# Router logits and values from one matmul a token tile, with the second normalisation folded into the value weights

## Chip, cores and metric

The kernel runs on one core of a Trainium2 chip, as one program with five instruction streams: TensorE (PE in the rows; PEld is its weight loads), VectorE (DVE), ScalarE (ACT), GpSimd (POOL) and SyncE (SP), which issues every DMA. The metric is device microseconds of one execution, as the median of several runs. Times inside the kernel come from one profiled execution and count from its first instruction.

## What is computed

Four sequences of 1024 tokens, 128 channels. The tokens are normalised once (`xn`). An attention block normalises them again, with weights `ln_w` and `ln_b`, and has 16 heads of 8 channels. Beside it a mixture of 8 experts works on `xn`, with the two best experts of each token weighted by a softmax. The result is `x + s * g`.

```python
xn = _layernorm(x)
# attention on xn
zn = (xn - mu) / jnp.sqrt(var + 1e-05) * ln_w + ln_b
q, k, v = heads_of(zn @ W_qkv + b_qkv)
attn = softmax(einsum('bhqd,bhkd->bhqk', q, k) / sqrt(8))
s = xn + einsum('bhqk,bhkd->bhqd', attn, v) @ W_proj + b_proj
# experts on xn
logits = xn @ Wr + br                        # 8 experts, best two kept
h = gelu(einsum('td,edh->eth', xn, W1) + b1) # hidden 512
out = einsum('etd,te->td', einsum('eth,ehd->etd', h, W2) + b2, weights)
g = silu(out)
x = x + s * g
```

## The kernel before, in words

**Stages.** The 4096 tokens are cut into 8 groups of 512 (`g`), each of 4 token tiles of 128 (`t`). First an expert phase runs over the groups, then an attention phase over 32 pairs of heads with 8 key tiles each: 256 blocks (`n`). Between them the attention needs, for each pair, the row maxima of its scores; those are computed in 32 units a pair, one matmul of 512 columns and one VectorE maximum each. In the kernel before, the 320 units of the first 10 pairs are computed within the expert phase (`EARLY`, L950 on TensorE, L1268 on VectorE), the other 704 within the attention blocks (L964; L1238 and L1242), three a block from block 2.

**Order of the work.** The order is written out by hand. Each group of experts is 32 slots; each engine has a plan of what it does in slot `s`, and `run_slots` issues the plans one slot after the other. In slot `s` of group `g`, TensorE issues in this order: what is left of the group before, the early units due in it (`EARLY_AT`), a step of `pre(g + 1)`, the up-projection of hidden chunk `s` (L912 to L914) and the down-projection of chunk `s - 3` (L928 or L933 to L936). VectorE takes its early maxima first in each slot. An engine that waits for a semaphore holds everything behind it in its own stream.

**`pre(g)`** prepares a group while the group before it is in the experts: moments (VectorE), the inverse roots (GpSimd, L631 and L643), `normalise` (L736), transposes `t1` to bank 5 (L859), copies to `xnT` and `xh` (L745, L746), `logits` (L874: four matmuls of 8 columns, `xnT` as weights, in two instructions each), `router_top` (L1121 to L1130), `z_scale` (L760), transposes `t2` to bank 4 (L866), `z_t` (L753), `qk` (L883, L884), `w_t` (L889), and last `v` (L895: four matmuls of 128 columns with `znT` as weights) with `values` on VectorE (L1172). Queries and keys are split into three bf16 parts by ScalarE (L770, L772), GpSimd (`rest` L594, `third` L601) and VectorE (`second` L1161). Group 0 has its `pre` ahead of the expert phase (`prepare_first`), together with the first expert weights, which ScalarE rounds (`weights_hi`, L730) and VectorE takes the rest of (`weights_lo`, L279).

**Row maxima on their way.** When a pair's 32 units are done, VectorE takes the smaller of the halves (`half_min`), GpSimd splits it into three bf16 parts (`neg_parts`, L615 to L621), VectorE turns them (`max_turn`, L1258), SP stores them (L428) and loads them as rows of the pair's queries (L436). There are two buffers for the turned maxima: `max_turn(p)` waits until the store of pair `p - 2` has landed. SP's stream fixes when a store is issued: pairs 2 and 3, for example, come after the last broadcast of expert weights of group 4 (`spread_w`).

**Attention block.** Four score matmuls (L986), three row maxima units (L964) and eight value instructions of the block two before (L1007) on TensorE; two exponentials of 1024 columns on ScalarE (L837). From block 243 (`ENDS_FROM`) on, the output projections and turns of the first six groups run beside (L1035, L1049, L1318 to L1334).

## Time and profile before

| What | us |
|---|---|
| median of 3 runs (1047.73 to 1049.97) | 1049.87 |
| the profiled execution, own time | 1048.33 |
| its span, first to last instruction | 1046.5 |
| group 0 prepared, up to its fifth chunk | 25.8 |
| experts of group 0 (28 slots left of it) | 48.3 |
| experts of groups 1 to 6, 32 slots each | 60.4, 61.6, 61.5, 65.3, 61.1, 62.2 |
| experts of group 7 (no `pre` beside it) | 57.5 |
| attention and the end | 542.9 |

The rows stand in the section below. A row of the time line gives the start, the length, the engine, the line, what is written and read, the shape and the count, and in brackets how long the engine stood idle before and what ended that. TensorE's matmuls are pipelined and their ends are modelled; how long TensorE is taken up is read from one start to the next, best from the starts of its weight loads.

### The profile page before, as it was taken

Reading aid. Unit: us, or ns where it says so; the run is one execution under the profiler, and the core shown is the slowest. Engines: PE = TensorE matmul, PEld = TensorE weight load, DVE = VectorE, ACT = ScalarE, POOL = GpSimd, SP = SyncE. Lnnn points to the kernel's source line nnn. Section 1 sums busy time; section 2 is a strip of 40 time slices with the busy share of each in tenths; the row PEclk is TensorE's granted clock in tenths of the full one; section 3 lists DMA queues with packets and bytes.
Section 4 is the critical chain, followed back from the end, with each engine's and each line's share of the span. In section 5 each row is a group of like instructions: output and inputs, shape, how many; then the busy total and the mean of one; then the engine's idle time right before and its main releaser. Section 6 shows DMA issues by size and latency. Waiting matters only on the chain.

```text
span 1046.5 us, 16996 instructions
## 1 busy us (share of the span) xinstructions
PE 1012.1 (97%) x5832; PEld 445.2 (43%) x5865; DVE 836.6 (80%) x1288; ACT 859.8 (82%) x1158; POOL 349.2 (33%) x432
## 2 busy tenths in 40 slices
PE   5999999999999999999999999999999999999997
PEld 3676666666666666666222222222222222222122
DVE  4667878888868788876699989999999999999733
ACT  6877667666756757666899999999999999999984
POOL 5786666656556575645201100001000010000100
PEclk9999999999999999999999999999999999999998
DMA  6432322415122141322412122121221212212113
GB/s 192 132 109 64 95 63 58 101 31 143 31 78 76 38 130 37 106 44 71 114 42 66 46 57 59 41 65 47 57 59 41 68 45 57 59 41 56 27 25 86
DMA packets 102955, 72.11 MB, mean 69 GB/s; under 512 B 25737, under 2 KB 87878, under 8 KB 102870
## 3 DMA queue, kind: packets, MB, share of 16 engines
q1 hardware_dynamic: 102870, 71.04, 26.2%
q8 instruction: 46, 0.75, 0.3%
q14 instruction: 39, 0.32, 0.1%
HBM read 53.12 MB, written 15.59 MB: 66 GB/s over the span
## 4 chain that ended last, share of the span: by engine, by line
PE 32%; ACT 17%; issue 3%; DVE 0%; POOL 0%; ACTq 0%; DVEq 0%; POOLq 0%
ACT p_ring L837 16%; PE psum L1007 15%; PE psum L986 10%; PE psum L964 6%; PE psum L1035 1%; PE psum L1049 0%; ACT o_sb L828 0%; DVE y L1318 0%; POOL h_lo L661 0%; PE psum L1041 0%; PE psum L928 0%; DVE y L1327 0%; DVE x_out L1334 0%; PE psum L1016 0%; ACT msa_t L845 0%
## 5 line engine op out<-in xcount | busy, mean ns | idle before, releaser
L837 ACT ACTIVATE p_ring<-psum 128x1024 f32<-128x1024 f32 x512 | 493.9, 1030 | 24.8 <-PE psum L986 16.6
L1238 DVE TENSOR_REDUCE neg_max_half<-psum 128x2 f32<-128x1024 f32 x235 | 288.2, 1227 | 47.5 <-PE psum L964 36.7
L1268 DVE TENSOR_REDUCE neg_max_half<-psum 128x1 f32<-128x512 f32 x320 | 209.7, 685 | 77.4 <-PE psum L950 62.4
L1007 PE MATMUL psum<-p_ring,v_sb 128*9 128x512 f32 x2048 | 268.4, 596 | 0.2 <-ACT o_sb L828 0.2
L799 ACT ACTIVATE h_hi<-psum,cols 128x512 fp32r<-128x512 f32 x192 | 132.6, 690 | 123.2 <-PE psum L914 122.6
L661 POOL TENSOR_TENSOR h_lo<-h_split,h_hi 128x512 fp32r<-128x512 f32 x128 | 165.7, 1297 | 158.0 <-ACT h_split L802 158.0
L986 PE MATMUL psum<-q_stack,k_stack 51*128 51x512 bf16 x1024 | 199.0, 386 | 8.0 <-ACT p_ring L837 6.9
L986 PEld LDWEIGHTS psum<-q_stack,k_stack 51*128 51x128 bf16 x1024 | 49.1, 93 | 313.4 <-ACT p_ring L837 301.2
L964 PE MATMUL psum<-k_max_stack,q_max_stack 48*128 48x512 bf16 x704 | 178.5, 379 | 0.0
L1242 DVE TENSOR_REDUCE neg_max_half<-psum 128x1 f32<-128x512 f32 x234 | 157.3, 672 | 0.0
L615 POOL CAST neg_max_parts<-neg_max_rest 128x16 bf16<-128x16 f32 x32 | 7.2, 225 | 445.7 <-DVE neg_max_rest L1251 445.4
L912 PE MATMUL psum<-xn_t_hi,w_lo 128*128 128x512 f32 x256 | 144.2, 563 | 0.4 <-ACT h_split L802 0.3
L802 ACT ACTIVATE h_split<-psum,cols 128x512 f32<-128x512 f32 x192 | 131.8, 686 | 0.0
L950 PE MATMUL psum<-k_max_stack,q_max_stack 128*128 128x512 bf16 x287 | 96.9, 385 | 5.6 <-DVE neg_max_half L1268 4.8
L914 PE MATMUL psum<-xn_t_lo,w_hi 128*128 128x512 f32 x256 | 101.5, 396 | 0.0
L913 PE MATMUL psum<-xn_t_hi,w_hi 128*128 128x512 f32 x256 | 101.3, 396 | 0.0
L936 PE MATMUL psum<-h_lo,w_hi 128*128 128x512 f32 x192 | 76.5, 399 | 1.4 <-POOL h_lo L661 1.4
L933 PE MATMUL psum<-h_hi,w_lo 128*128 128x512 f32 x192 | 76.0, 396 | 0.0
L934 PE MATMUL psum<-h_hi,w_hi 128*128 128x512 f32 x192 | 75.3, 392 | 0.0
L652 POOL TENSOR_TENSOR acc<-acc,prod 128x512 f32<-128x512 f32 x48 | 63.5, 1324 | 15.6 <-DVE prod L1203 15.5
L1007 PEld LDWEIGHTS psum<-p_ring,v_sb 128*9 128x9 f32 x2048 | 31.3, 88 | 83.0 <-issue 79.8
L928 PE MATMUL psum<-h_full,w_full 128*128 128x512 f32 x128 | 65.3, 591 | 0.0
(117 smaller groups left out, 959.2 us busy)
## 6 DMA issues: line engine op xcount, KB each, us to landing
expert_w_bc<-expert_w_dram SPq DMA_DIRECT2D x64, 256.0 KB, 5.0
k_rows_dram<-qk_parts SPq DMA_DIRECT2D x24, 256.0 KB, 2.8
q_max_stack<-q_rows_dram SPq DMA_DIRECT2D x64, 96.0 KB, 2.5
k_max_stack<-k_rows_dram SPq DMA_DIRECT2D x64, 96.0 KB, 2.5
q_stack<-q_rows_dram SPq DMA_DIRECT2D x64, 96.0 KB, 2.5
k_stack<-k_rows_dram SPq DMA_DIRECT2D x64, 96.0 KB, 2.5
q_rows_dram<-qk_parts SPq DMA_DIRECT2D x8, 384.0 KB, 2.6
xz<-in_L_attn_z_dram SPq DMA_DIRECT2D x8, 256.0 KB, 4.4
```

Source lines behind the costliest of these rows:

```text
L661: pool.tensor_tensor(hl[:, (g * HS + j) % HR, :], h32[:, (g * HS + j) % FR, :], hh[:, (g * HS + j) % HR, :].bitcast(F32), ALU.subtract)\
L799: act.activation(hh[:, (g * HS + j) % HR, :], up, ACT.Gelu, bias=col(C_B1 + i))\
L802: act.activation(h32[:, (g * HS + j) % FR, :], up, ACT.Gelu, bias=col(C_B1 + i))\
L837: act.activation(p_sb[:, n % PR, a, :, :].rearrange("p h t -> p (h t)"), scores_bank[s % 2], ACT.Exp, scale=SCALE).then_inc(S("P"), 1)
L912: pe.matmul(o, w1l[:, e, ws], G(xh, g), start=True, stop=False)
L914: pe.matmul(o, w1h[:, e, ws], G(xl, g), start=False, stop=True).then_inc(S("h"), 1)
L964: pe.matmul(max_bank(u)[:, :], q_m[rows, p % 2, t * P:(t + 1) * P], k_m[rows, p % 2, hh, c * TG:(c + 1) * TG], start=True, stop=True).then ...
L986: i = pe.matmul(scores_bank[s % 2][:, hh * TG:(hh + 1) * TG], k_s[rows, slot, kt * P:(kt + 1) * P], q_s[rows, slot, a * TG:(a + 1) * TG], ...
L1007: i = pe.matmul(o_bank[at:at + VR, :], v_sb[:, b * KT + kt, 2 * (p % PB) + hh, :], p_sb[:, n % PR, a, hh, :], start=(kt == 0), stop=(kt == ...
L1238: dve.tensor_reduce(flat[:, at[0]:at[1] + 1:at[1] - at[0]], psum[:, 5 * TG:7 * TG].rearrange("p (u t) -> p u t", u=2), AX.X, ALU.max, nega ...
L1242: dve.tensor_reduce(flat[:, at[0]:at[0] + 1], max_bank(units[0]), AX.X, ALU.max, negate=True).then_inc(S("R"), 1)
L1268: dve.tensor_reduce(mx[:, p % MXR, c, hh * NT + t:hh * NT + t + 1], early_bank[m % 2], AX.X, ALU.max, negate=True).then_inc(S("R"), 1)
```

## The change

Values are no longer computed from `znT`. As the second normalisation scales a token and then weighs channels, `v` is `r * (xn @ (ln_w * W_v)) + (ln_b @ W_v + b_v)`, with `r` the token's second inverse root (`nwt[:, 4]`; the mean of `xn` is zero). So the value weights are multiplied by `ln_w` once, in group 0, the router's weights stand beside them, and one matmul of 136 columns a token tile (tile `lv`, over the end of bank 4 and most of bank 5) gives values and logits. VectorE scales and adds the bias in four instructions, one a token tile, in slot 15. TensorE's `v` step goes; `t2`, which writes bank 4, waits for the values; it moves from slot 15 to 16, `qk` from 18 to 19, `w_t` from 21 to 22, in group 0 to 26. `second` and `rest` move one slot back, `third` stays.

Weights 6 to 15 are rounded in halves, one half a slot, and weights 6 and 7 move from the preparation into group 0. Early are 304 units (nine and a half pairs), 10 in 7 slots where it was 40 in 27; the other 16 units go to the attention blocks, and the store of a pair's maxima now stands ahead of the load in a block of SP's stream.

```diff
-wqkv_sb = fs("wqkv_sb", [P, 3 * D])
-wr_sb = fs("wr_sb", [P, E])
+wqkv_sb = fs("wqkv_sb", [P, 3 * D + E])
+wvr_sb = wqkv_sb[:, 2 * D:3 * D + E]
...
+lv_at = 5 * TG - (D + E)
+lv = psum[:, lv_at:lv_at + TT * (D + E)].rearrange("p (t c) -> p t c", c=D + E)
...
-EARLY_PAIRS = 10
-EARLY = EARLY_PAIRS * 4 * NT
+EARLY_PAIRS = 9
+EARLY = EARLY_PAIRS * 4 * NT + 2 * NT
...
-    return MAX_FROM + (4 * NT * (p + 1 - EARLY_PAIRS) - 1) // TRIO
+    return MAX_FROM + (4 * NT * (p + 1) - EARLY - 1) // TRIO
...
-EARLY_AT = [HT + 4 + (27 * m) // 40 for m in range(EARLY)]
+EARLY_AT = [HT + 4 + (7 * m) // 10 for m in range(EARLY)]
...
-    sp.dma_start(wr_sb[:, :], w_r).then_inc(S("wr"), 16)
+    sp.dma_start(wqkv_sb[:, 3 * D:3 * D + E], w_r).then_inc(S("wr"), 16)
...
-    sp.dma_start(wqkv_sb[:, :], w_qkv).then_inc(S("wqkv"), 16)
+    sp.dma_start(wqkv_sb[:, 0:3 * D], w_qkv).then_inc(S("wqkv"), 16)
...
+    sp.dma_start(bv_bc[:, :], b_qkv[2 * D:3 * D].partition_broadcast(P)).then_inc(S("bv"), 16)
...
-    sp.dma_start(bv_bc[:, :], b_qkv[2 * D:3 * D].partition_broadcast(P)).then_inc(S("bv"), 16)
...
-        for p in {2: [0], 3: [1], 4: [2, 3], 5: [4], 6: [5, 6], 7: [7, 8]}.get(g, []):
+        for p in {2: [0], 3: [1], 4: [2, 3], 5: [4], 6: [5, 6], 7: [7]}.get(g, []):
...
-    sp_max_rows(sp, EARLY_PAIRS)
+    sp_max_rows(sp, EARLY_PAIRS + 1)
...
-    sp.wait_ge(S("qp_st"), NG * QP_ST)
-    sp_max_rows(sp, EARLY_PAIRS + 1)
...
+        if n in turn_at:
+            sp_store_max(sp, turn_at[n])
...
-        if n in turn_at:
-            sp_store_max(sp, turn_at[n])
...
-        return {4: [rsqrt(g, 1)], 8: [rsqrt(g, 2)], 21: [rest(0)], 22: [rest(1)],
+        return {4: [rsqrt(g, 1)], 8: [rsqrt(g, 2)], 22: [rest(0)], 23: [rest(1)],
...
-    def weights_hi(n):
+    def weights_hi(n, half=None):
...
-        act.wait_ge(S(f"w_raw{slot}"), 16 if slot == n else 32)
-        w = HID if n % 2 == 0 else SC * D
-        act.activation(hi[:, e, :], raw(n)[:, 0:w], ACT.Copy).then_inc(S("w_hi"), 1)
+        w = (HID if n % 2 == 0 else SC * D)
+        at = slice(0, w) if half is None else slice(half * w // 2, (half + 1) * w // 2)
+        if half != 1:
+            act.wait_ge(S(f"w_raw{slot}"), 16 if slot == n else 32)
+        i = act.activation(hi[:, e, at], raw(n)[:, at], ACT.Copy)
+        if half != 0:
+            i.then_inc(S("w_hi"), 1)
...
         def x_t():
...
-            wait(act, "lg", g, 1, 0)
+            wait(act, "lv", g, 1, 0)
...
-            wait(act, "v", g, 1, 0)
+            wait(act, "k", g, 1, 0)
...
-        return {7: [normalise], 10: [x_t], 13: [z_scale], 15: [z_t], 17: [tanh], 19: [qk(0)], 21: [qk(1)], 23: [w_t]}
+        def value_weights():
+            act.wait_ge(S("lnb_v"), 1)
+            act.activation(wvr_sb[:, 0:D], wvr_sb[:, 0:D], ACT.Copy, scale=col(C_LNW))\
+                .then_inc(S("wv"), 1)
+        return {7: [normalise], 9: [value_weights] if g == 0 else [], 10: [x_t], 13: [z_scale], 17: [z_t, tanh],
+                20: [qk(0)], 22: [qk(1)], 24 if g else 27: [w_t]}
...
-    prepare_first(pre, experts, {9: hi(range(2)), 12: hi(range(2, 4)), 24: hi(range(4, RAW))})
-    expert_phase(experts, pre, first={2 * (n - RAW) + 5: hi([n]) for n in range(RAW, 2 * E)})
+    pieces = {}
+    for n in range(6, 2 * E):
+        at = 1 + 2 * (n - 6)
+        pieces[at] = [lambda n=n: weights_hi(n, 0)]
+        pieces[at + 1] = [lambda n=n: weights_hi(n, 1)]
+    prepare_first(pre, experts, {9: hi(range(2)), 12: hi(range(2, 4)), 24: hi(range(4, 6))})
+    expert_phase(experts, pre, first=pieces)
...
         def t2():
...
-            wait(pe, "vd", g, 1, 0)
+            wait(pe, "vd", g, 1, 1)
...
-        def logits():
+        def value_bias():
+            pe.wait_ge(S("cols"), 1)
+            pe.wait_ge(S("wqkv"), 16)
+            pe.matmul(b7[:, 0:D], col(C_LNB).broadcast_to([P, P]), wqkv_sb[:, 2 * D:3 * D],
+                      start=True, stop=True).then_inc(S("lnb_v"), 1)
...
+        def logits_and_values():
...
+            wait(pe, "kf", g, 1, 0)
...
+                pe.wait_ge(S("wv"), 1)
...
-                m = pe.matmul(b5[:, t * E:(t + 1) * E], xnT[:, t * P:(t + 1) * P], wr_sb[:, :],
-                              start=True, stop=True)
-            m.then_inc(S("lg"), 1)
+                m = pe.matmul(lv[:, t, :], xnT[:, t * P:(t + 1) * P], wvr_sb, start=True, stop=True)
+            m.then_inc(S("lv"), 1)
...
-        def v():
-            wait(pe, "kf", g, 1, 1)
-            for t in range(TT):
-                m = pe.matmul(b6[:, t * P:(t + 1) * P], znT[:, t * P:(t + 1) * P], wqkv_sb[:, 2 * D:3 * D],
-                              start=True, stop=True)
-            m.then_inc(S("v"), 1)
-        return {9: [t1], 12: [logits], 15: [t2], 18: [qk], 21: [w_t], 25: [v]}
+        return {8: [value_bias] if g == 0 else [], 9: [t1], 12: [logits_and_values], 16: [t2], 19: [qk], 22 if g else 26: [w_t]}
...
         def router_top():
-            wait(dve, "lg", g, 1, 1)
+            wait(dve, "lv", g, 1, 1)
...
-            ch.mark(dve.tensor_tensor(lg[:, :, :], b5[:, 0:TT * E].rearrange("p (t e) -> p t e", e=E),
+            ch.mark(dve.tensor_tensor(lg[:, :, :], lv[:, :, D:D + E],
...
+        def value_bias():
+            dve.wait_ge(S("lnb_v"), 1)
+            dve.wait_ge(S("bv"), 16)
+            dve.tensor_tensor(bv_bc[:, :], b7[:, 0:D], bv_bc[:, :], ALU.add).then_inc(S("bv_done"), 1)
...
         def values():
-            wait(dve, "v", g, 1, 1)
+            wait(dve, "lv", g, 1, 1)
...
-                dve.wait_ge(S("bv"), 16)
+                dve.wait_ge(S("bv_done"), 1)
+            wait(dve, "nwt", g, 2, 2)
...
-            dst = v_sb[:, g * TT:(g + 1) * TT, :, 0:DH] if isinstance(g, int) else \
-                v_sb[:, bass.ds(g * TT, TT), :, 0:DH]
-            dve.tensor_tensor(dst, b6[:, :].rearrange("p (t h d) -> p t h d", h=H, d=DH),
-                              bv_bc[:, :].rearrange("p (h d) -> p h d", h=H).unsqueeze(1)
-                              .broadcast_to([P, TT, H, DH]), ALU.add).then_inc(S("vd"), 1)
-        return {0: [x_here, spread(0, 1)], 1: [spread(1, 4)], 3: [moments], 12: [low_x], 15: [router_top],
+            for t in range(TT):
+                i = dve.scalar_tensor_tensor(
+                    v_sb[:, g * TT + t, :, 0:DH], lv[:, t, 0:D].rearrange("p (h d) -> p h d", h=H),
+                    nwt[:, 4, t:t + 1], bv_bc[:, :].rearrange("p (h d) -> p h d", h=H), ALU.mult, ALU.add)
+            i.then_inc(S("vd"), 1)
+        return {0: [x_here, spread(0, 1)], 1: [spread(1, 4)], 3: [moments], 11: [value_bias] if g == 0 else [], 12: [low_x], 14: [router_top], 15: [values],
...
-                24: [second(0)], 25: [second(1)], 28: [values]}
+                25: [second(0)], 26: [second(1)]}
...
-        dve.wait_ge(S("vd"), NG)
+        dve.wait_ge(S("kf"), NG)
...
-    prepare_first(pre, experts, {12: lo(range(2)), 14: lo([2]), 17: lo([3]), 27: lo(range(4, RAW))}, AHEAD_V)
-    expert_phase(experts, pre, first={2 * (n - RAW) + 6: lo([n]) for n in range(RAW, 2 * E)}, extra=beside, foremost=passes)
+    prepare_first(pre, experts, {12: lo(range(2)), 14: lo([2]), 17: lo([3]), 27: lo([4]), 29: lo([5])}, AHEAD_V)
+    expert_phase(experts, pre, first={2 * (n - 6) + 3: lo([n]) for n in range(6, 2 * E)}, extra=beside, foremost=passes)
...
```

## Rows read from the trace of the kernel before

**Rows 1.** Page, part 1: busy us (share) x instructions of each engine.

```profile
PE 1012.1 (97%) x5832; PEld 445.2 (43%) x5865; DVE 836.6 (80%) x1288; ACT 859.8 (82%) x1158; POOL 349.2 (33%) x432
```

**Rows 2.** Windows, groups 0, 2, 4: us, busy by engine, PEclk, DMA.

```profile
25.70:74.00 48.30, 46.81 (x195) 34.20 (x194) 31.71 (x57) 40.47 (x75) 39.04 (x38) 0.99 0.40 116
...
134.40:196.00 61.60, 61.02 (x257) 40.84 (x262) 49.83 (x95) 42.58 (x74) 38.32 (x39) 1.00 0.29 76
...
257.50:322.80 65.30, 62.62 (x257) 42.08 (x262) 49.40 (x95) 42.58 (x74) 37.64 (x39) 0.97 0.27 69
```

**Rows 3.** Time line, weight loads, group 2: start, us, what, [idle before].

```profile
164.40 0.10 PEld L950 LDWEIGHTS psum<-k_max_stack,q_max_stack 128*128 128x128 bf16 x1 [0.28 <-issue]
...
166.01 0.12 PEld L950 LDWEIGHTS psum<-k_max_stack,q_max_stack 128*128 128x128 bf16 x2 [0.27 <-DVE neg_max_half L1268]
...
167.84 0.10 PEld L950 LDWEIGHTS psum<-k_max_stack,q_max_stack 128*128 128x128 bf16 x1 [0.27 <-issue]
```

**Rows 4.** TensorE's matmuls in time, slot 25: value matmuls and next up-projection.

```profile
182.19 1.05 PE L895 MATMUL psum<-wqkv_sb,zn_t 128*128 128x128 f32 x8
...
183.00 0.48 PE L912 MATMUL psum<-xn_t_hi,w_lo 128*128 128x512 f32 x1
```

**Rows 5.** Groups by line and shape: busy us, mean ns | idle before.

```profile
L1172 DVE TENSOR_TENSOR v_sb<-psum,bv_bc 128x512 f32<-128x512 f32 x8 | 5.4, 679 | 0.0
...
L730 ACT ACTIVATE w_hi<-ffn_t 128x512 fp32r<-128x512 f32 x5 | 3.1, 629 | 0.0
```

**Rows 6.** VectorE in time, slots 15 and 16 of group 2.

```profile
162.55 1.29 DVE L1268 TENSOR_REDUCE neg_max_half<-psum 128x1 f32<-128x512 f32 x2 [1.07 <-PE psum L950]
...
163.76 0.18 DVE L1121 TENSOR_TENSOR logits<-psum,br_bc 128x32 f32<-128x32 f32 x1
...
164.60 0.74 DVE L1203 SCALAR_TENSOR_TENSOR prod<-psum,cols,expert_w_bc 128x512 f32<-128x512 f32 x1
```

**Rows 7.** GpSimd in time, slot 26: its last low part there.

```profile
187.68 1.29 POOL L661 TENSOR_TENSOR h_lo<-h_split,h_hi 128x512 fp32r<-128x512 f32 x1
```

**Rows 8.** TensorE's weight loads in time, end of slot 29 there.

```profile
189.47 0.19 PEld L936 LDWEIGHTS psum<-h_lo,w_hi 128*128 128x128 f32 x1
```

**Rows 9.** The DMA queue's issues in time, group 4.

```profile
299.50 2.17 SPq L428 DMA_DIRECT2D neg_max_dram<-neg_max_t  x4
```

**Rows 10.** VectorE in time, group 4: a turn of row maxima.

```profile
304.69 0.24 DVE L1258 STREAM_TRANSPOSE neg_max_t<-neg_max_parts 128x64 bf16<-128x64 bf16 x1 [3.34 <-DMA neg_max_dram<-neg_max_t]
```

**Rows 11.** TensorE's weight loads in time beside it.

```profile
305.57 0.10 PEld L950 LDWEIGHTS psum<-k_max_stack,q_max_stack 128*128 128x128 bf16 x1 [2.25 <-DVE neg_max_half L1268]
```

**Rows 12.** Busy time by window just after (columns as in rows 2).

```profile
306.60:309.80 3.20, 3.20 (x14) 2.50 (x12) 2.55 (x6) 1.27 (x2) 2.08 (x2) 0.50 0.00 0
```

**Rows 13.** TensorE's weight loads in time, preparation of group 0.

```profile
22.25 0.10 PEld L889 LDWEIGHTS psum<-ident,router 128*32 128x32 f32 x1 [3.01 <-DVE router L1154]
...
23.84 2.04 PEld L895 LDWEIGHTS psum<-wqkv_sb,zn_t 128*128 128x128 f32 x8
```

**Rows 14.** ScalarE in time, same stretch.

```profile
20.98 0.70 ACT L772 ACTIVATE qk_parts<-psum,cols 128x512 bf16<-128x512 f32 x1
...
24.01 1.96 ACT L730 ACTIVATE w_hi<-ffn_t 128x512 fp32r<-128x512 f32 x4
...
27.16 0.69 ACT L799 ACTIVATE h_hi<-psum,cols 128x512 fp32r<-128x512 f32 x1 [1.18 <-PE psum L914]
```

**Rows 15.** Exponentials (L837) by window: blocks 16 to 231, then 237 to 241.

```profile
537.71:978.68 440.97, 416.36 (x432) 1.00 0.21 53
...
989.04:998.89 9.85, 9.48 (x11) 1.00 0.21 49
```

**Rows 16.** The page's part 6: a DMA's kind, count, size, us to landing.

```profile
q_stack<-q_rows_dram SPq DMA_DIRECT2D x64, 96.0 KB, 2.5
```

**Rows 17.** TensorE's weight loads in time, start of block 248.

```profile
1012.77 0.10 PEld L986 LDWEIGHTS psum<-q_stack,k_stack 51*128 51x128 bf16 x2 [0.86 <-issue]
```

**Rows 18.** VectorE in time, block 243: the first sum of the ends.

```profile
1002.49 0.69 DVE L1327 TENSOR_TENSOR y<-y,ffn_t 128x512 f32<-128x512 f32 x1
```

## The prediction

> **What bounds the kernel now.** I read the page's busy times first, then windows of one group of experts each, then the single instructions. TensorE is busy for 1012.1 of 1046.5 us, VectorE for 836.6, ScalarE for 859.8 [rows 1]. As an average that hides two stages. In the expert phase TensorE is the bound: in a plain group, 2, it works 61.02 of 61.60 us while VectorE has 49.83 and ScalarE 42.58 [rows 2]. So an instruction taken off TensorE there shortens the group, as long as nobody else makes TensorE wait. What one early unit costs is seen from start to start of slots: a slot with one unit takes 166.01 − 164.40 = 1.61 us, one with two 167.84 − 166.01 = 1.83, so 0.22 to 0.23 a unit [rows 3]. In the attention the exponentials run without a break (440.97 us for 432 of them, 2.04 us a block, [rows 15]); TensorE is nearly as full, and less work on TensorE would bring little there.
>
> **The change part by part.** The sum is made against the profiled execution, 1048.33 us, which lies 1.5 us under the median of the runs, 1049.87.
>
> *The value matmuls.* They take TensorE from 182.19 to 183.00, 0.81 us, plus the load ahead: 0.85 a group [rows 4]. The merged matmul has 136 columns instead of the value step's 128, so it should last as long as that one (x 136/128, 0.86) and the logits' own time disappears in it. Bounds: 0.7 to 0.95 saved. Groups 1 to 6 beside their predecessors' experts, that is six preparations (the one beside group 0 is counted below): 6 x 0.85 = **−5.1 us**.
>
> *What that costs: `t2` now waits for the values.* VectorE's one instruction of 679 ns [rows 5] becomes four of 128 columns. Between an instruction of 32 columns (0.18) and one of 512 (0.68) lies 1.04 ns a column [rows 5, 6], so one of 128 takes 0.28 and four 1.1 us; bounds 0.7 (as the one) and 1.5. In group 2 the last early maximum of slot 15 is over at 163.76 [rows 6]. `router_top`, today behind it, fits into the 1.07 us of idle time ahead of these maxima. So the values would end near 164.9. TensorE begins slot 16 at 164.40 [rows 3], without `t2` (half a value step, 0.4) at 164.0, and comes to `t2` after one or two early units at 164.2 to 164.45: it waits 0.4 to 0.7. Where slot 15 has one early unit only, VectorE is 0.6 earlier and the slot 0.22 shorter: a wait of 0 to 0.4. By the new rhythm slot 15 has two units in groups 1 and 4 and one in the other four: 2 x 0.7 + 4 x 0.25 = **+2.4 us**, between 0 and 7 (1.2 in all six). Behind the waiting `t2` stand the up- and down-projections of slot 16, and so ScalarE and GpSimd; `combine`, which the values push back by 1.1 us on VectorE, is not needed on TensorE before four slots later.
>
> *Query and key parts.* `second` moves into the slot of `third`, so GpSimd waits for VectorE within slot 25 and 26, and the low part of the hidden chunk queues behind it. That part ends today at 187.68 + 1.29 = 188.97 [rows 7], and TensorE needs it at 189.47 [rows 8]. Without the value step TensorE comes 0.85 us earlier. This leaves a lack of 0.3 us or nothing: I take 0.15 x 6 = **+0.9 us**, bounds 0 and 3.
>
> *Sixteen early units less.* 16 x 0.23 [rows 3] = **−3.7 us** on TensorE (3.2 to 4.2), and 16 maxima of VectorE with it.
>
> *The turn that waits.* Group 4 takes 65.30 us where group 2 takes 61.60 [rows 2]. The reason: VectorE sits 3.34 us in front of the turn of pair 4, until 304.69, for the landing of a store [rows 10] which SP had issued at 299.50, behind group 4's broadcasts [rows 9]. TensorE waits for VectorE's maxima for 2.25 us [rows 11], and right after that the granted clock is at 0.50 [rows 12], 1.2 GHz. By the new rhythm pair 4 is done in slot 147 instead of 143 and turned in 154 instead of 150, while the store keeps its place behind slot 147. Four slots are 7 us, more than the 3.34 missing: **−3.7 us** (65.30 − 61.60). Bounds: 0, if another store becomes the late one, and −3.7. Next late would be the store of pair 5 (issued after slot 211, turn of pair 7 moved from 215 to 221). The Trainium skill, DMA: Bandwidth & Descriptors, section "Anatomy of one DMA — SWDGE (gpsimd) path", gives a fixed cost of about 2 us a DMA, of which most is the receipt of the write; that is for another issuing path, and here 4.6 us lay between the issue of pair 2's second store (about 300.1) and 304.69. By 2 us the stall would have been under 1 us, and this term −1; the trace decides.
>
> *Start and group 0.* TensorE stands 3.01 us in front of `w_t`, for VectorE's router, and holds up(3) behind it; then come the value matmuls at half clock, 2.04 us [rows 13]. Both go: up(3) now stands ahead of `w_t`. ScalarE is then late next: `qk` over at 21.6, the gelu of chunk 3 (0.6), two weights instead of four (half of 1.96), `w_t` 0.25 and four halves of about 0.33 (half of 629 ns) come to 24.8, and the value weights' scaling and its wait for `W_qkv` push all this by 0.4: chunk 4's gelu at about 25.2 instead of 27.16 [rows 5, 14]. That is −2.0. In group 0 the value step brings 0.85 more. The halves give ScalarE some 2 us more in a group where it has 40.47 of 48.30 [rows 2]; that costs nothing only where they fall into its idle slots, and TensorE has only 1.5 us of idle time there to win. I take 0.6: **−3.45 us** in all, bounds −1 and −5.
>
> *Attention.* 16 more units are 5.3 blocks with maxima. Blocks 16 to 231, with them, take 440.97 / 216 = 2.04 us, blocks 237 to 241, without, 9.85 / 5 = 1.97 [rows 15]: 5.3 x 0.07 = **+0.4 us**. Pair 31's maxima are turned in block 244 instead of 239, behind the first sum of the ends on VectorE, which is over at 1002.49 + 0.69 [rows 18]; then come store and load on SP. With 2.5 us each from issue to landing [rows 16] and 1 us of issue each they are in place at about 1010.5, and block 248 begins at 1012.77 [rows 17]: 2 us to spare. With 4.6 us each, as in the expert phase, it would be 2 us late: bounds 0 and +2. I take 0. The store moved ahead of the load in SP's stream holds up nothing else: the heads' transfers of that block are issued before.
>
> Sum: −5.1 + 2.4 + 0.9 − 3.7 − 3.7 − 3.45 + 0.4 = −12.3. 1048.33 − 12.3 = 1036.0 for an execution like the profiled one, **1037.5 us** as the median of runs.
>
> **The rivals.** (a) *VectorE takes the bound.* It has 49.83 of 61.60 us [rows 2] and loses 1 us of maxima but gains 0.5 for values; around slots 14 to 17 it is asked for more than the slots last. If `t2` waits 1.2 us in each group and the low parts 0.5: 10.2 instead of 3.3, 1044.5. For it: the idle 1.07 us is the only one there. Against: no wait of TensorE for VectorE stands in group 2 today outside what weight loads hide.
>
> (b) *The stall moves.* Another turn waits for its store, and the 3.7 stay: 1041. Against it are the four to seven slots that each turn gains.
>
> (c) *Slower: waits long enough to lower the clock.* If the values come 2 us or more after `t2`'s place, each group has what group 4 has today: a wait of 2.25 us, then half clock, 3.7 us in all. In seven preparations 26 us instead of 2.4: 1037.5 + 23.5 = 1061. The point is a wait of 2 us; 0.7 is my largest. A 3.7 in only three of seven gives 1046. The Trainium skill speaks for this case: TensorE: Matmul & The Clock Gate, section "HAM oscillation — how this bites in real kernels", tells of a kernel whose TensorE idled for data in every tile and came back at half clock each time. The trace has it once in this stretch, after 2.25 us, and not after shorter waits.
>
> (d) *The merged matmul doesn't save.* If 136 columns across a bank's end or weights loaded for them take twice the value step, 0.85 x 7 is lost: 1043.5.
>
> **How the numbers follow.** Forecast, 1033 to 1041: 0.62. (a) 0.15, (b) 0.10, (c) 0.06, (d) 0.04; 0.03 for a start that is better than I think (−5) with no waits, 1031. Range for 8 in 10: from 1031.5 to 1044.5, which takes in (b), (d) and most of (a). A measurement of this kernel can tell about 0.2%, 2 us, from no change. Faster by more: all but (c) and a tail of (a), 0.91; within: 0.03; slower: 0.06.
>
> **What would show it.** Right: groups 1 to 6 at 59 to 60.5 us with group 4 among them; no line for values on TensorE, L874's successor as long as before; `t2`'s loads with an idle time below 1 us, released by VectorE; no granted clock of 0.50 between the start and the first attention blocks; chunk 4's gelu near 25 us; attention blocks 237 to 241 at 2.04. Wrong: a turn with an idle time of over 1 us, a gap over 2 us ahead of `t2`, or an idle time of TensorE's score loads at block 248.

## The result and the profile after

The changed kernel takes 1046.51 us (median of 8 runs) where the kernel before takes 1049.68, measured beside it: a ratio of 0.9971, 95% interval 0.9958 to 0.9984. It is faster by 0.3%. I had forecast 1037.5 us with a range of 1031.5 to 1044.5; the sign is right, the gain is a quarter of the forecast, and the time lies outside the range. The profiled execution has a span of 1044.8 us against 1046.5.

First the page's busy times of the changed kernel (they answer [rows 1]), then windows. The windows' columns are those of [rows 2]: stretch, length, then PE, PEld, DVE, ACT and POOL busy, granted clock, DMA share, GB/s.

```profile
PE 1004.4 (96%) x5772; PEld 435.4 (42%) x5803; DVE 847.6 (81%) x1308; ACT 859.9 (82%) x1169; POOL 351.9 (34%) x432
```

The first four windows split the span from the weight load of chunk 4's up-projection on: group 0, groups 1 to 6, group 7 up to the first exponential, the attention. The last two are groups 2 and 4.

```profile
21.97:74.57 52.60, 46.60 (x186) 32.61 (x187) 35.40 (x62) 42.91 (x89) 41.42 (x41) 1.00 0.39 106
74.57:445.40 370.83, 360.54 (x1473) 238.52 (x1500) 299.44 (x569) 254.65 (x444) 231.64 (x238) 1.00 0.29 75
445.40:501.45 56.05, 55.72 (x224) 37.56 (x226) 36.95 (x57) 37.50 (x58) 29.84 (x27) 1.00 0.25 57
501.45:1044.81 543.36, 530.43 (x3854) 119.18 (x3854) 465.47 (x587) 508.61 (x547) 38.79 (x108) 0.99 0.21 56
...
135.51:197.35 61.84, 60.26 (x249) 39.70 (x251) 49.86 (x97) 42.31 (x74) 38.02 (x39) 1.00 0.28 76
260.72:322.66 61.94, 60.07 (x247) 39.68 (x252) 50.88 (x97) 42.61 (x74) 38.46 (x41) 1.00 0.30 73
```

The same cut in the trace of the kernel before:

```profile
25.76:74.03 48.27, 46.78 (x195) 34.14 (x194) 31.65 (x57) 40.41 (x75) 39.01 (x38) 0.99 0.40 116
74.03:446.18 372.15, 366.46 (x1531) 245.43 (x1559) 298.01 (x561) 255.58 (x444) 228.32 (x239) 1.00 0.30 76
446.18:504.04 57.86, 57.25 (x229) 37.92 (x232) 39.31 (x65) 37.53 (x58) 30.72 (x31) 1.00 0.23 51
504.04:1046.52 542.48, 528.62 (x3838) 118.20 (x3838) 455.99 (x574) 508.46 (x547) 37.97 (x104) 0.99 0.22 56
```

Differences by stage, forecast beside them:

```
stage                 forecast   measured
start (to chunk 4)      -2.0       -3.8    21.97 - 25.76
group 0 from there      -1.45      +4.3    52.60 - 48.27
groups 1 to 7           -9.2       -3.1    370.83 + 56.05 - 372.15 - 57.86
attention               +0.4       +0.9    543.36 - 542.48
sum                    -12.25      -1.7
```

In groups 1 to 6 TensorE's work did fall, from 366.46 to 360.54 us, but the stretch fell by only 1.3: its idle time grew from 5.7 to 10.3. Group 4, 65.30 us in [rows 2], is a plain group now, and plain group 2 is no shorter than it was. What TensorE waited for, from 74 to 500 us of the changed kernel:

```profile
engine line waited for: us in total, times, longest us
PE psum L880 <- DVE v_sb L1192: 6.4, 6, 2.1
PE psum L965 <- DVE neg_max_half L1289: 3.0, 8, 0.9
```

L880 is `t2`, and v_sb is written by the new values step on VectorE. VectorE, GpSimd and TensorE's weight loads in group 2 at slots 14 to 16 (the place of [rows 6] in the kernel before):

```profile
162.24 0.18 DVE L1136 TENSOR_TENSOR logits<-psum,br_bc 128x32 f32<-128x32 f32 x1
...
162.86 0.61 DVE L1143 TENSOR_TENSOR router<-logits,top 128x32 f32<-128x32 f32 x1
163.40 1.32 DVE L1145 TENSOR_TENSOR router<-logits,top 128x32 f32<-128x32 f32 x1
164.64 0.68 DVE L1289 TENSOR_REDUCE neg_max_half<-psum 128x1 f32<-128x512 f32 x1
165.24 1.11 DVE L1192 SCALAR_TENSOR_TENSOR v_sb<-psum,newton,bv_bc 128x128 f32<-128x128 f32 x4
```

```profile
162.15 2.52 POOL L661 TENSOR_TENSOR h_lo<-h_split,h_hi 128x512 fp32r<-128x512 f32 x2 [3.79 <-ACT h_split L811]
```

```profile
165.43 0.10 PEld L965 LDWEIGHTS psum<-k_max_stack,q_max_stack 128*128 128x128 bf16 x1 [1.12 <-issue]
166.46 0.42 PEld L880 LDWEIGHTS psum<-ident,xz 128*128 128x128 f32 x4 [0.94 <-issue]
```

The four values instructions last 1.11 us, as forecast. But `router_top` lasts from 162.24 to 164.72, 2.5 us, where it took 0.84 before. Its last two instructions, a subtract and a compare of 32 columns, take 0.61 and 1.32 us, and the second ends at 164.72, within 0.05 us of the end of GpSimd's second low part (162.15 + 2.52 = 164.67). Behind it the maximum comes late (so an early unit waits 1.12) and then the values (so `t2` waits 0.94). The same stands in every group from 1 to 6, but not to the same length: in groups 2, 3 and 5 both instructions are long (the compare 1.32 us each time), in groups 1, 4 and 6 only the subtract (0.63 to 1.00), and the compare takes 0.18. In group 3 the wait ahead of `t2` is 2.17 us, and right behind it the granted clock is at half for 3.41 us from 229.37 on:

```profile
228.12 0.42 PEld L880 LDWEIGHTS psum<-ident,xz 128*128 128x128 f32 x4 [2.17 <-issue]
```

```profile
229.00:233.00 4.00, 4.00 (x13) 2.59 (x12) 2.00 (x6) 2.12 (x5) 1.03 (x1) 0.57 0.32 64
```

What went as forecast shows as well: the merged matmul (TensorE, group 2), pair 4's turn on VectorE without idle time (it answers [rows 10]), and chunk 4's gelu at 23.94 on ScalarE, earlier still than forecast (27.16 in [rows 14], forecast 25.2).

```profile
156.68 1.09 PE L896 MATMUL psum<-wqkv_sb,xn_t 128*128 128x136 f32 x8
```

```profile
313.14 0.23 DVE L1279 STREAM_TRANSPOSE neg_max_t<-neg_max_parts 128x64 bf16<-128x64 bf16 x1
```

```profile
23.94 0.67 ACT L808 ACTIVATE h_hi<-psum,cols 128x512 fp32r<-128x512 f32 x1
```

### The profile page after: what moved, and what is told of

Read it like the earlier page. It is cut to its first block, busy times and chain, and to the rows that moved or that the text cites. A ratio compares the mean times of both kernels' runs of the same rounds, so it can differ in the third digit from the quotient of the medians.

```text
span 1044.8 us, 16924 instructions
## 1 busy us (share of the span) xinstructions
PE 1004.4 (96%) x5772; PEld 435.4 (42%) x5803; DVE 847.6 (81%) x1308; ACT 859.9 (82%) x1169; POOL 351.9 (34%) x432
## 4 chain that ended last, share of the span: by engine, by line
PE 69%; ACT 17%; DVE 6%; issue 4%; POOL 1%; ACTq 0%; another core or an unknown queue 0%; DVEq 0%; POOLq 0%
ACT p_ring L851 16%; PE psum L1022 16%; PE psum L1001 10%; PE psum L979 6%; PE psum L965 5%; PE psum L927 5%; PE psum L929 5%; PE psum L928 5%; PE psum L943 4%; PE psum L951 3%; PE psum L948 3%; PE psum L949 3%; DVE neg_max_half L1289 2%; PE psum L1050 1%; DVE ffn_t L1235 1%
## 5 line engine op out<-in xcount | busy, mean ns | idle before, releaser
L1259 DVE TENSOR_REDUCE neg_max_half<-psum 128x2 f32<-128x1024 f32 x240 | 294.2, 1226 | 48.6 <-PE psum L979 38.2
L1289 DVE TENSOR_REDUCE neg_max_half<-psum 128x1 f32<-128x512 f32 x304 | 199.7, 684 | 74.6 <-PE psum L965 60.6
L979 PE MATMUL psum<-k_max_stack,q_max_stack 48*128 48x512 bf16 x720 | 182.8, 379 | 0.2
L1263 DVE TENSOR_REDUCE neg_max_half<-psum 128x1 f32<-128x512 f32 x240 | 161.2, 671 | 0.0
L965 PE MATMUL psum<-k_max_stack,q_max_stack 128*128 128x512 bf16 x273 | 94.3, 387 | 4.1 <-DVE neg_max_half L1289 3.0
L802 ACT ACTIVATE h_full<-psum,cols 128x512 f32<-128x512 f32 x64 | 44.1, 689 | 31.8 <-PE psum L929 31.1
```

The source lines that it names most:

```text
L965: pe.matmul(early_bank[m % 2][:, :], q_m[:, p % 2, t * P:(t + 1) * P], k_m[:, p % 2, hh, c * TG:(c + 1) * TG], start=True, stop=True).then ...
L979: pe.matmul(max_bank(u)[:, :], q_m[rows, p % 2, t * P:(t + 1) * P], k_m[rows, p % 2, hh, c * TG:(c + 1) * TG], start=True, stop=True).then ...
L1259: dve.tensor_reduce(flat[:, at[0]:at[1] + 1:at[1] - at[0]], psum[:, 5 * TG:7 * TG].rearrange("p (u t) -> p u t", u=2), AX.X, ALU.max, nega ...
L1263: dve.tensor_reduce(flat[:, at[0]:at[0] + 1], max_bank(units[0]), AX.X, ALU.max, negate=True).then_inc(S("R"), 1)
L1289: dve.tensor_reduce(mx[:, p % MXR, c, hh * NT + t:hh * NT + t + 1], early_bank[m % 2], AX.X, ALU.max, negate=True).then_inc(S("R"), 1)
```

## The experiments

Theory **PORT** (the two traces suggest it, rows above): a VectorE instruction with two operands in SBUF stands still while a GpSimd instruction that reads SBUF runs, and moving `router_top` from slot 15 to slot 14 put it beside two of those. Rivals: the wait of `t2` for the values by itself (WAIT), too much work for VectorE there in any order (LOAD), the weights in halves (HALVES). Each kernel is compared with the kernel before on the same chip.

```
                                       median us   ratio to before [95%]
changed kernel                          1046.51    0.9971 [0.9958, 0.9984]
e1 before + rhythm of early units       1041.29    0.9917 [0.9904, 0.9930]
e2 changed, t2 two slots later          1046.34    0.9967 [0.9955, 0.9979]
e3 changed, values ahead                1034.66    0.9859 [0.9845, 0.9872]
e4 changed, weights whole               1048.66    0.9998 [0.9982, 1.0015]
e5 changed, router_top in slot 15       1048.22    0.9992 [0.9982, 1.0001]
e6 e1 + router_top in slot 14           1042.25    0.9933 [0.9919, 0.9947]
e7 e3 + two weights' low parts later    1033.36    0.9853 [0.9837, 0.9868]
e8 e1 + GpSimd subtraction in slot 15   1041.60    0.9923 [0.9894, 0.9952]
e9 e1 + GpSimd memsets in slot 15       1041.33    0.9920 [0.9892, 0.9949]
```

**e1: the rhythm alone.** On the kernel before, with the changes of SP's stream that go with it:

```diff
-        EARLY_PAIRS = 10
-        EARLY = EARLY_PAIRS * 4 * NT
+        EARLY_PAIRS = 9
+        EARLY = EARLY_PAIRS * 4 * NT + 2 * NT
...
-        EARLY_AT = [HT + 4 + (27 * m) // 40 for m in range(EARLY)]
+        EARLY_AT = [HT + 4 + (7 * m) // 10 for m in range(EARLY)]
```

> The kernel before with nothing but the new rhythm: 304 early units, 10 in 7 slots, 16 units moved to the attention, store ahead of load. If the prediction's two terms hold by themselves (16 units at 0.23 us off TensorE, group 4's stall of 3.7 us gone, +0.4 to 0.9 in the attention), 1042.7 us where the kernel before has 1049.7, with group 4 at about 61.3 us and no granted clock of 0.50 in it. If the early units were not on the path, or the stall moves to another turn, the gain is 3 us or less: 1046.5 or more.

Measured 1041.29. The windows of e1, groups 1 to 6 and group 7:

```profile
75.04:439.71 364.67, 361.94 (x1521) 243.10 (x1548) 294.78 (x551) 254.84 (x444) 229.84 (x239) 1.00 0.30 78
439.71:495.77 56.06, 55.54 (x224) 37.55 (x226) 36.95 (x57) 37.50 (x58) 29.85 (x27) 1.00 0.24 51
```

Groups 1 to 7 are 9.3 us shorter than before, where the two terms "Sixteen early units less" and "The turn that waits" came to 7.4. The turn is as forecast: group 4 goes from 65.3 to 61.5 us, by 3.8. The other groups give 5.5, more than the 3.2 to 4.2 set down for the units; where the surplus comes from was not tried. So this part by itself is worth more than the whole change: the other parts together, in the order in which the change has them, cost about 5 us.

**e2: give `t2` more time.** For groups from 1 on `t2` moves from slot 16 to 18, and what follows it by one or two slots:

```diff
-                return {8: [value_bias] if g == 0 else [], 9: [t1], 12: [logits_and_values], 16: [t2], 19: [qk], 22 if g else 26: [w_t]}
+                return {8: [value_bias] if g == 0 else [], 9: [t1], 12: [logits_and_values], 18 if g else 16: [t2], 20 if g else 19: [qk], 23 if g else 26: [w_t]}
```

> The changed kernel with t2 two slots later (slot 18) and what follows it (z_t, qk, its copies, the parts) one or two slots later, in all groups but the first. Theory WAIT: what the change loses is t2 standing in front of the values; in the changed kernel's trace t2 waits 8.9 us in all in seven preparations, and one wait of 2.27 us brought half clock on top. Then the t2 waits fall to nothing and the time to about 1037 us. Theory LOAD: VectorE simply has more to do around slots 14 to 17 than these last, and TensorE waits for it at the early units instead: 1043 us or more, with gaps of about 1 us ahead of early score loads in slots 15 to 18.

Nothing is gained (1046.34). (The longest wait of the changed kernel's `t2` is the 2.17 us shown above, not 2.27.) TensorE's longest group of waits in the same stretch:

```profile
PE psum L965 <- DVE neg_max_half L1289: 9.3, 17, 1.5
```

No wait for v_sb is left, and the waits for maxima, 3.0 us before, are 9.3. The wait belongs to no one semaphore: VectorE is late, and whoever asks it next stands. WAIT falls.

**e3: the values ahead of the pair.** The copy of the logits stays first, the values follow at once, and MAX8, subtract and compare (`router_best`, the rest of `router_top`) go to slot 15. The instructions are the same.

```diff
-  ... 14: [router_top], 15: [values],
+  ... 14: [router_top, values], 15: [router_best],
```

> The changed kernel with the values in slot 14, right behind the one instruction that takes the logits out of PSUM, and the rest of the router's first step (the maxima of eight, two subtractions and comparisons) behind it in slot 15. VectorE does the same instructions. Theory PORT: these two small router instructions have both operands in SBUF and stand still while GpSimd works (0.61 and 1.32 us instead of 0.19 and 0.18 in the changed kernel's group 2, ending with GpSimd's instruction); in slot 14 GpSimd has low parts to do, in slot 15 none. Then VectorE is about 1.5 us earlier with the values, t2's waits of 0.9 to 2.1 us go to 0.5 or less, and the time to about 1038 us. Theory LOAD: the same work in the same slots, so TensorE waits as long, only elsewhere: 1045 us.

1034.66 us, 12 under the changed kernel and better than PORT expected. Groups 0, 1 to 6 and 7:

```profile
22.50:73.61 51.11, 46.45 (x186) 32.67 (x186) 36.05 (x62) 42.97 (x89) 41.55 (x41) 1.00 0.38 110
73.61:433.60 359.99, 357.64 (x1473) 237.67 (x1500) 292.62 (x569) 254.82 (x444) 232.01 (x238) 1.00 0.30 78
433.60:489.62 56.02, 55.69 (x224) 37.56 (x226) 36.96 (x57) 37.52 (x58) 29.89 (x27) 1.00 0.25 57
```

Groups 1 to 6 take 359.99 us against 370.83, with the same instructions. VectorE in group 2:

```profile
159.87 0.18 DVE L1136 TENSOR_TENSOR logits<-psum,br_bc 128x32 f32<-128x32 f32 x1
159.97 1.12 DVE L1194 SCALAR_TENSOR_TENSOR v_sb<-psum,newton,bv_bc 128x128 f32<-128x128 f32 x4
...
162.00 0.37 DVE L1145 TENSOR_TENSOR router<-logits,top 128x32 f32<-128x32 f32 x1
162.29 0.18 DVE L1147 TENSOR_TENSOR router<-logits,top 128x32 f32<-128x32 f32 x1
```

The values are over at 161.09, 27.9 us behind the start of the group (133.14); in the changed kernel it is 30.8 (166.35 − 135.51). The pair takes 0.37 and 0.18 us, and `t2` waits for nothing. LOAD in the form "in any order" falls.

**e4: the weights whole.** `weights_hi` and the low parts on VectorE in the places and sizes of the kernel before:

```diff
-            prepare_first(pre, experts, {9: hi(range(2)), 12: hi(range(2, 4)), 24: hi(range(4, 6))})
-            expert_phase(experts, pre, first=pieces)
+            prepare_first(pre, experts, {9: hi(range(2)), 12: hi(range(2, 4)), 24: hi(range(4, RAW))})
+            expert_phase(experts, pre, first={2 * (n - RAW) + 5: hi([n]) for n in range(RAW, 2 * E)})
...
```

> The changed kernel with the expert weights rounded whole and when the kernel before did it (6 and 7 in the preparation). Group 0 lasts 52.6 us from its fifth chunk in the changed kernel, 48.3 in the kernel before. Theory HALVES: ScalarE's 20 half instructions in its slots are the cause; group 0 goes back to about 48.5 us, the start to about 23, the time to 1043.5. Rival: group 0 loses to the wait of t2 (2 us) and to low parts that are late (1.5 to 1.8 us, three times) because everything starts 3.8 us earlier while GpSimd and VectorE are still at the preparation; then group 0 stays above 51 us and the time between 1045.5 and 1048.

1048.66, not better than with halves and just above the rival's span, and group 0 from chunk 4 on still takes 51.9 us (22.98 to 74.88). HALVES falls as the cause of group 0's loss.

**e5: the same order, one slot later.** `router_top` returns to slot 15, the values stay behind it.

```diff
-  ... 14: [router_top], 15: [values],
+  ... 15: [router_top, values],
```

> The changed kernel with router_top moved from slot 14 to slot 15, ahead of the values: the same VectorE instructions in the same order, only later, and now beside a slot in which GpSimd has no low part to make. Theory PORT (a VectorE instruction with two SBUF operands stands still while GpSimd's instruction with SBUF operands runs): router_top takes 0.84 us again in place of 2.4, the four values instructions end some 0.7 us earlier in each group although they are queued a slot later, and the waits ahead of t2 shrink by that: 8 times 0.7 to 1.0, so about 1040 us (1038 to 1042.5) against 1046.5. Rival LOAD (VectorE has too much to do between the logits and t2, whatever the order and the neighbour): router_top keeps its length, everything is a slot later and the waits ahead of t2 grow by up to 1 us a group: 1046.5 to 1054 us.

Here PORT is right on the instructions and wrong on the time. VectorE in group 2 (start 137.64):

```profile
165.78 0.18 DVE L1136 TENSOR_TENSOR logits<-psum,br_bc 128x32 f32<-128x32 f32 x1
...
166.41 0.47 DVE L1143 TENSOR_TENSOR router<-logits,top 128x32 f32<-128x32 f32 x1
166.80 0.18 DVE L1145 TENSOR_TENSOR router<-logits,top 128x32 f32<-128x32 f32 x1
166.91 1.11 DVE L1192 SCALAR_TENSOR_TENSOR v_sb<-psum,newton,bv_bc 128x128 f32<-128x128 f32 x4
```

The pair is quick again, but slot 15's maxima stand ahead of it, and the values end 30.4 us behind the group's start (168.02 − 137.64), hardly earlier than the 30.8 of the changed kernel. The waits for v_sb are 8.0 us instead of 6.4, and the time is 1048.22, in LOAD's span. So the hold is one way to be late and the queue of slot 15 another; here they cost about the same.

**e6: the hold without the values.** e1, with `router_top` alone moved to slot 14.

```diff
-  ... 12: [low_x], 15: [router_top],
+  ... 12: [low_x], 14: [router_top],
```

> The kernel before with the rhythm of the early units alone (1041.3 us), and of the rest only router_top moved from slot 15 to slot 14, into the place that the change gives it; no values, no merged matmul. PORT: router_top lasts about 2.4 us in place of 0.84 in groups 1 to 7, with its two long instructions ending with GpSimd's low parts, and the early maxima queued behind it come about 1.5 us late, so that early units wait: 0.3 to 1 us in each of 6 groups, 1043 to 1047 us. LOAD: without the values VectorE has room, router_top lasts 0.84 us in slot 14 as well, and the time stays at 1041.3 us (1040 to 1042.5).

The pair takes 0.77 and 1.10 us in the mean (rows below), but the time is 1042.25, under PORT's 1043 and 1 us over e1 with intervals that overlap. In the profiles groups 1 to 6 take 366.99 us against 364.67 in e1. So without the values VectorE takes up most of the hold; it is the hold with the values queued behind it that stops TensorE for long.

**e8, e9: is it GpSimd?** e1, `router_top` in slot 15, with an idle GpSimd instruction beside it whose result nobody reads.

In e8 it reads SBUF (i3 is the identity):

```diff
+                    ch.sync()
+                    ch.mark(pool.tensor_tensor(spare[:, :, :], i3, i3, ALU.subtract))
```

In e9 it only writes:

```diff
+                    for _ in range(3):
+                        ch.sync()
+                        ch.mark(pool.memset(spare[:, :, :], 0.0))
```

> The kernel before with the rhythm of the early units alone, and one idle instruction added on GpSimd in slot 15 of groups 1 to 7, beside router_top, which stays in slot 15: a subtraction of 128x384 elements that reads SBUF, about 1 us; nobody reads its result. PORT: the subtract and the compare of router_top, 0.42 and 0.18 us in the kernel without it, take 1 to 1.5 us together, and the second of them ends when GpSimd's instruction does; the span moves by 0 to 2 us, as router_top moved to slot 14 did (+1.0). Rival SLOT (what made the pair slow in slot 14 was another thing of that slot, such as late operands or PSUM traffic): 0.42 and 0.18 us as before.

> The same with three memsets of 128x384 in place of the subtraction, together about 1 us of GpSimd in slot 15 that writes SBUF and reads nothing. If what holds VectorE is GpSimd's reading, the pair keeps its 0.42 and 0.18 us; if any instruction of GpSimd holds it, the pair takes 0.8 to 1.3 us together. I expect the first.

The pair of VectorE (subtract, then compare), five groups each, in 150 to 450 us: count, then busy us and mean ns. First e1, e6, e8 and e9, one fence each:

```profile
L1126 DVE TENSOR_TENSOR router<-logits,top 128x32 f32<-128x32 f32 x5 | 2.1, 415 | 0.2
L1128 DVE TENSOR_TENSOR router<-logits,top 128x32 f32<-128x32 f32 x5 | 0.9, 180 | 0.0
```

```profile
L1126 DVE TENSOR_TENSOR router<-logits,top 128x32 f32<-128x32 f32 x5 | 3.8, 766 | 0.2
L1128 DVE TENSOR_TENSOR router<-logits,top 128x32 f32<-128x32 f32 x5 | 5.5, 1100 | 0.0
```

```profile
L1131 DVE TENSOR_TENSOR router<-logits,top 128x32 f32<-128x32 f32 x5 | 2.6, 512 | 0.2
L1133 DVE TENSOR_TENSOR router<-logits,top 128x32 f32<-128x32 f32 x5 | 3.6, 725 | 0.0
```

```profile
L1131 DVE TENSOR_TENSOR router<-logits,top 128x32 f32<-128x32 f32 x5 | 2.1, 414 | 0.2
L1133 DVE TENSOR_TENSOR router<-logits,top 128x32 f32<-128x32 f32 x5 | 0.9, 180 | 0.0
```

595 ns in e1, 1866 in slot 14, 1237 with the added subtraction (828 ns each), 594 with three memsets that keep GpSimd busy longer (3 x 418 ns). The 595 of e1 has a hold in it too: in four of its five groups GpSimd's low part still runs when the subtract begins, which then takes 0.46 to 0.47 us; in the fifth it takes 0.19. In e9 the subtract takes 0.19 us in groups 1 and 4, where only a memset runs beside it, and the compare 0.18 to 0.19 beside memsets in all six. A reading GpSimd instruction holds VectorE's pair, a writing one doesn't. SLOT falls. The Trainium skill says it so: SBUF — State Buffer, section "Who interferes with whom", lets a VectorE instruction with two SBUF inputs contend with a GpSimd instruction that reads SBUF and not with one that only writes, and calls the ports that they share an exclusive lock. These four kernels agree with it on reading and writing. By their medians e8 and e9 can't be told from e1; in the profiles, one each, groups 1 to 6 take 366.32 us in e8 and 364.55 in e9 (364.67 in e1).

**e7: group 0.** The same hold stands in group 0, where VectorE makes the weights' low parts. On VectorE of the changed kernel two of them take 3.09 us beside GpSimd's query and key parts, and one alone 0.67; the statistics of the next token group (L1112, L1121) come behind them, GpSimd's work on these statistics behind that, and GpSimd's low parts last, at 30.83:

```profile
23.46 3.09 DVE L281 TENSOR_TENSOR w_lo<-ffn_t,w_hi 128x512 fp32r<-128x512 f32 x2
26.47 0.86 DVE L1112 BATCH_NORM_STATS2 bn_parts<-xz 128x6 f32<-128x128 f32 x4
27.25 0.67 DVE L281 TENSOR_TENSOR w_lo<-ffn_t,w_hi 128x512 fp32r<-128x512 f32 x1
```

```profile
23.28 2.85 POOL L601 TENSOR_TENSOR qk_parts<-qk_full,qk_parts 128x512 bf16<-128x512 f32 x2 [0.36 <-DVE qk_parts L1176]
...
30.83 2.49 POOL L661 TENSOR_TENSOR h_lo<-h_split,h_hi 128x512 fp32r<-128x512 f32 x2
```

```diff
-            prepare_first(pre, experts, {12: lo(range(2)), 14: lo([2]), 17: lo([3]), 27: lo([4]), 29: lo([5])}, AHEAD_V)
-            expert_phase(experts, pre, first={2 * (n - 6) + 3: lo([n]) for n in range(6, 2 * E)}, extra=beside, foremost=passes)
+            prepare_first(pre, experts, {12: lo(range(2)), 14: lo([2]), 17: lo([3])}, AHEAD_V)
+            expert_phase(experts, pre, first={1: lo([4]), 2: lo([5]), **{2 * (n - 6) + 3: lo([n]) for n in range(6, 2 * E)}}, extra=beside, foremost=passes)
```

> The kernel with the values first (1034.7 us), with VectorE's low parts of weights 4 and 5 moved behind the statistics of the next token group, from 24.0 to 27.1 us (1.5 us each beside GpSimd's query and key parts) to about 28 us. COLLISION (group 0 loses its start gain where these instructions and GpSimd's hold each other up): the waits of TensorE at 28.1 and 30.9 us (1.3 us each) go, 1032 us (1031.5 to 1033.5). Rival MOVED (VectorE has the same work to do before expert 2, so that the waits come a few us later, at the weights themselves or at the statistics): 1034.7 us (1034 to 1036).

Group 0 from chunk 4 on goes from 51.11 to 50.29 us (72.72 − 22.43): of the two waits aimed at, the first shrinks by some 0.7 us, the second stays. The median, 1033.36, lies at the upper end of COLLISION's span, but only a part of its mechanism came, and the interval overlaps that of e3 (1034.66); so e7 decides nothing between COLLISION and MOVED. The rest of group 0's loss, about 2 us against the kernel before, lies in waits that e7 leaves as they are (next section).

## Why the prediction missed

**The step that failed** is the sentence "`router_top`, today behind it, fits into the 1.07 us of idle time ahead of these maxima", and with it the term +2.4 for the wait of `t2`. The instruction lengths of [rows 6] were taken over to another slot. In slot 15 of group 2 of the kernel before GpSimd's low parts are just over when the pair begins; in slot 14 they run, and the pair takes 1.6 us more (0.61 + 1.32 where 0.19 + 0.18 stood). With the 1.1 us of values behind it VectorE then ends 2.9 us later than in e3. The price of the late values is 10.9 us: groups 1 to 7 take 426.88 us, in e3 416.01, and the one fall of the clock (1.7 us, half of 3.41) is in it. That is beyond the bound of 7 I had given.

That the hold reaches TensorE shows within the changed kernel: groups 2, 3 and 5, where both instructions are held, take 1.8, 3.8 (with the fall of the clock) and 1.9 us more than in e3; groups 1, 4 and 6, where only the subtract is, 1.4, 1.3 and 0.7. How much of the 10.9 is the hold and how much the new order by itself is not shown, as no run has this order in these slots without the hold; e5 pays as much with the queue of slot 15 in its place.

The trace of before could have shown it. The subtract that takes 0.19 us in group 2 takes 0.47 to 0.49 in groups 1, 3, 4 and 6, up to the end of GpSimd's low part; here in group 3:

```profile
225.16 0.47 DVE L1128 TENSOR_TENSOR router<-logits,top 128x32 f32<-128x32 f32 x1
```

```profile
223.06 2.52 POOL L661 TENSOR_TENSOR h_lo<-h_split,h_hi 128x512 fp32r<-128x512 f32 x2 [4.00 <-ACT h_split L802]
```

Lengths of one and the same VectorE instruction that differ by a factor of two are a sign, and the prediction read group 2 alone.

**The other terms of groups 1 to 7** held in sum, the units' with more than their bound (e1). e3 has them without the failed one: 416.01 against 430.01 before, −14.0, where −5.1 + 0.9 − 3.7 − 3.7 = −11.6 was forecast. The rhythm brought 9.3 of it (e1; forecast 7.4), the merged matmul with the moved query and key parts the other 4.7 (e3 against e1; forecast 4.2). The merged matmul's cost of nothing is shown by its eight instructions in 1.09 us. On the turn, the estimate by the Trainium skill (DMA: Bandwidth & Descriptors, section "Anatomy of one DMA — SWDGE (gpsimd) path") would have given −1; e1's group 4 takes 61.5 us against 65.3 in the kernel before, and the trace decides for −3.7.

**Start and group 0** missed by 4.0 us: −3.45 forecast, +0.5 measured. The start brought −3.8 where −2.0 was forecast, and the group behind it gave all of it back (+4.3). Both figures are blurred: in the kernel before the granted clock is at half from 23.17 to 26.58 us, across the border of the two, and in e1, which runs the same instructions in this stretch, from 33.99 to 37.40. e1's start takes 24.38 us and the rest of its group 0 50.66, together 75.04 where the kernel before has 74.03. Against e1 the changed kernel gains 2.4 us and gives back 1.9. I had named this risk for the halves ("costs nothing only where they fall into its idle slots"), but e4 shows that the halves are not the cause. What TensorE waits for, from 22 to 74.5 us of the changed kernel:

```profile
PE psum L951 <- POOL h_lo L661: 2.6, 3, 1.2
PE psum L880 <- DVE v_sb L1192: 1.4, 1, 1.4
PE psum L951 <- DVE h_lo L1207: 1.1, 1, 1.1
...
PE psum L910 <- DVE router L1169: 0.8, 1, 0.8
```

In the kernel before only 1.1 us of waits for GpSimd's low parts and 0.3 for ScalarE stand behind the start. So `t2` waits for the values beside group 0 as well, for which the forecast had no term; `w_t` (L910) still waits for VectorE's router, where the forecast let this wait go; and the low parts come later. About 1 us of the miss is the order on VectorE (e3: −0.4 in all, `t2` no longer waits), 0.9 the low parts of weights beside GpSimd (e7: −1.3 in all). GpSimd's 2.6 and the router's 0.8 us stand in e7 too; what would take them away was not tried.

**Attention** +0.9, forecast +0.4: right in sign, and within its bounds of 0 and +2.

**The rivals.** (a), "VectorE takes the bound", is the case that came: 1044.5 with waits of 1.2 us in each group; the trace has v_sb waits of 6.4 us in six groups and 3.0 for maxima. My argument against it, that no such wait stood in group 2, looked at a VectorE without the new work. (c) came once, with a gap over 2 us ahead of `t2`, which I had named as a sign of being wrong: after the wait of 2.17 us the clock was at half, as after 2.25 in [rows 11, 12], and not after waits of 0.94 and 1.12. But the length of the wait alone doesn't decide it: in e4 the weight loads of `t2` in group 3 stand idle for 2.17 us too, in e5 those beside group 0 for 3.07, and the clock is full from there to the end of the experts. The Trainium skill's rule on kernels whose TensorE idles for data again and again (TensorE: Matmul & The Clock Gate, section "HAM oscillation — how this bites in real kernels") thus bore on one group of the six; by e4's trace such a wait can also pass without it. (b) and (d) fell, by the turn's row and the merged matmul's. Added up: −12.25 forecast, +8.5 for `t2`, −2.4 for the rest of groups 1 to 7, +4.0 for start and group 0, +0.5 for attention give −1.7.

## What to carry to other kernels

A VectorE instruction's length in the trace holds only beside the neighbour that it had: before one with two SBUF operands is moved, read what GpSimd does at the new place, and whether it reads SBUF. When a step gets a new consumer, put what the consumer needs ahead of everything else on that engine; here the same instructions in another order were worth 12 us. And a change of several parts is best measured part by part: the rhythm alone beat the whole.

## What the runs showed of the hardware

The hold lasts to the end of GpSimd's instruction, whatever the length of VectorE's: 1.32 us for a compare that takes 0.18. I had not expected that a pair of such instructions would wait twice, once for each of two GpSimd instructions in a row (0.61 and 1.32 us in slot 14). In the changed kernel it does so in three of six groups. In the other three the compare takes its 0.18 us, and GpSimd's second instruction lasts 1.34 to 1.35 us instead of 1.28, as if it were now the one that waits.

At the passage into the attention the clock is at half for 3.41 us in the kernel before and in the changed kernel, 6.83 in e1 and e3 and not at all in e7, with the same work there in all but the kernel before (16 units less): attention takes 542.48, 543.36, 543.90, 544.16 and 541.40 us. What decides this was not tried; it is as large as many of the terms above, and one profile of each kernel can't tell it from them.
